# An expert kernel of 224 blocks: a transpose moved one step later, expert numbers loaded eight at a time, four buffers for output rows

## The chip, the core and the metric

The kernel runs on one core of a Trainium2 chip. A core has five engines, each with its own instruction stream: PE (TensorE, matrix products and transposes; PEld is its weight load), DVE (VectorE), ACT (ScalarE), POOL (GpSimd) and SP (SyncE, which here only starts DMAs). Each engine takes its instructions in the order in which the program lists them; a wait on a semaphore holds the instruction that carries it and all behind it on that engine. The metric is the device time of one execution in microseconds (us); lower is better.

## The reference

A transformer block with adaptive layer norm over x of 8 x 512 x 256, in float32:

```python
h = layernorm(x) * (1 + ca) + sa
x = x + ga * (h + causal_attention(h))
h = layernorm(x) * (1 + cb) + sb
x = x + gb * (routed(h) + shared(h))
# routed: 32 experts, 6 chosen per token by sigmoid scores (4 of 8 groups first), weights normalised, x 2.5
#   expert(h) = (silu(h @ gate.T) * (h @ up.T)) @ down.T,   inner size 128
# shared: the same form with inner size 256, for all tokens
```

## The kernel before

**First part (to about 322 us).** Eight batches of 512 tokens pass through norm, attention, second norm, routing and the shared expert. DVE works out the chosen experts and a place for each of the 6 copies of a token; POOL scatters the rows (256 values, 16-bit places, 32 weights) to DRAM with indirect DMAs, sorted by expert. A table of 224 blocks of 128 rows is built from the counts; each block has one expert.

**Expert part (about 322 to 763 us).** `run_blocks` goes through the 224 blocks in "turns" of eight (XG = 8). Each engine has its own list of stages and a list of skews: in step r a stage with skew s works on block r - s. The stages of a block are:

- SP `load_rows` (L486): 128 rows from DRAM into one of eight buffers; for block i it waits until block i - 8 is transposed and its DVE product is done.
- PE `turn_rows` (L829, two transposes), ACT `copy_rows` (L1025, PSUM to SBUF).
- PE `up` (L840, gate and up projection, four matmul instructions), ACT `silu` (L1031) on the gate half.
- DVE `load_expert` (L1426, one register), `read_dest` (L1436, output places), `hidden` (L1445, product of silu, row weight and up half).
- PE `turn_hidden` (L852, transpose of that product), ACT `copy_hidden` (L1037), PE `down` (L873, two matmul instructions whose stationary operand is the copy).
- ACT `copy_out` (L1045), POOL `scatter_outputs` (L584, indirect DMA to `y_dram`).

The skews set the order. Before, PE has `[turn_rows, up, load_expert, turn_hidden, down]` with `[0, 1, 0, 2, 3]`; ACT has `[copy_rows, silu, copy_hidden, copy_out]` with `[0, 1, 2, 3]`; DVE has 1 for all. The first four turns are written out (HEAD) and carry, `between` the blocks, what is left of batch 7: its ranks and places, its shared expert, the second half of the table. From turn 16 on (block 128) the finished tokens are summed `in_turn`: two tiles of 128 tokens per turn, each a load of 768 KB by SP (L506, into `shared` and `ga_all`, at steps 3 and 6 of a turn), then five DVE operations (L1509, L1515, L1521, L1528, L1534) and a store by ACT. This covers 24 of 32 tiles.

**End.** When all outputs are in DRAM, SP loads the last 8 tiles into `gu_s` (L514); PE adds four of the six rows of a token (L884), DVE the rest (L1567 to L1580), ACT stores.

Of the kernel before, what the change touches and what calls it, by code (L numbers as in the profile page):

```python
# [5 lines left out]
P = 128  # L6
ALU = mybir.AluOpType
# [16 lines left out]
XG = 8  # L24
YT = 8
PE_ROWS = 4


def build_adaln_block(nc, x, wT, gateT, bias, guT, dnT, sguT, sdnT, cT, wmod, out):
# [20 lines left out]
    HEAD, PAD_TURN, PADS = 4, 2, 4  # L50
    TABLE_AT, TABLE_TURNED = 13, 29
    RANKS_AT, PIECES_AT = 1, 5
# [10 lines left out]
    with ExitStack() as ctx:  # L63
        def sb(name, shape, dt=F32):
            return ctx.enter_context(nc.sbuf_tensor(name, shape, dt))

        def sem(name):
            return ctx.enter_context(nc.semaphore(name))
# [54 lines left out]
        h = [sb(f"h{p}", [P, NT, D]) for p in (0, 1)]  # L123
        rows = [sb(f"rows{p}", [P, NT, ROW]) for p in (0, 1)]
        hT = sb("hT", [P, KD, S])
# [6 lines left out]
        th = sb("th", [P, S])  # L132
        sh = sb("sh", [P, KI, S])
        esig = sb("esig", [P, NT, E])
# [48 lines left out]
        piece = h2T[:, 1, S - D:S]  # L183
        row_bufs = [rows[0][:].rearrange("p t r -> p (t r)")[:, D * j:D * (j + 1)] for j in range(TILES)]
        total = row_bufs
        yb = [h[n // NT][:, n % NT, :] for n in range(XG)]
# [104 lines left out]
        y_scattered = [sem(f"y_scattered{n}") for n in range(XG)]  # L291
        y_loaded = [sem(f"y_loaded{k}") for k in range(YT)]
        tile_loaded = [sem(f"tile_loaded{j}") for j in range(TILES)]
        tile_free = [sem(f"tile_free{j}") for j in range(TILES)]
        tile_halved = sem("tile_halved")
# [89 lines left out]


        yt_place = gu_s[:].rearrange("p k e n -> p (k e n)")
# [3 lines left out]
        LEFT = NT * SUMMED  # L391
        assert B * NT - LEFT == YT

# [7 lines left out]

        yt_early = [shared[:], ga_all[:, 2:8, :].rearrange("p b d -> p (b d)")]
        assert TOP_K * D == KD * 2 * SI + KI * D and B >= 8

# [10 lines left out]
        def _(sp):  # L415
# [79 lines left out]
            def load_tile(b, half, k):  # L495
                if k not in (3, 6):
                    return
                j = (3, 6).index(k)
                if j == 0:

                    for n in range(XG):
                        sp.wait_ge(y_scattered[n], 16 * (HALF_TURNS * b + half + FIRST_SUM - 2))
                        apart(sp)
                sp.wait_ge(tile_free[j], HALF_TURNS * b + half + 1)
                apart(sp)
                sp.dma_start(yt_early[j], outputs_of(NT * b + TILES * half + j)).then_inc(tile_loaded[j], 16)  # L506
# [88 lines left out]
        def _(pe):  # L595
# [262 lines left out]
            def down(i, q, n, at):  # L858
# [12 lines left out]
                if isinstance(i, int) and 0 <= i - PIECES_AT < NT:  # L871
# [4 lines left out]

            run_blocks(pe, [turn_rows, up, load_expert, turn_hidden, down], [0, 1, 0, 2, 3], HEAD,
                       later=lambda: pe.wait_ge(table_loaded, 2))
# [11 lines left out]
        def _(act):  # L890
# [162 lines left out]

            run_blocks(act, [copy_rows, silu, copy_hidden, copy_out], [0, 1, 2, 3], 1, in_turn=store_sums)

# [8 lines left out]
        def _(dve):  # L1064
# [350 lines left out]

            choose_groups(B - 1, lambda: share(B - 1, 0))
            share(B - 1, 1, to=4)
            choose_experts(B - 1, (B - 1) % 2)
            dve.wait_ge(table_loaded, 1)
            for j in range(TILES):  # L1420
                dve.sem_inc(tile_free[j], 1)

            expert_reg = [dve.alloc_register(f"dve_expert{n}") for n in range(XG)]

            def load_expert(i, q, n, at):
                dve.reg_load(expert_reg[n], expert_row[0:1, bass.ds(i, 1)])  # L1426

            def read_dest(i, q, n, at):

                e = dve.snap(expert_reg[n], min_val=0, max_val=E - 1)  # L1430
                dve.wait_ge(xg_loaded[n], 16 * (q + 1))
                apart(dve)
                if not (isinstance(i, int) and i < XG):
                    dve.wait_ge(y_scattered[n], 16 * q)
                    apart(dve)
                v.tensor_scalar(dest[n][:], xg[n][:, DEST:WEIGHT].bitcast(I16)[:, bass.ds(e, 1)], -1.0, None, ALU.add  # L1436
                                ).then_inc(dest_ready, 1)

            def hidden(i, q, n, at):
                e = dve.snap(expert_reg[n], min_val=0, max_val=E - 1)  # L1440
# [45 lines left out]
            def last_batch(r):  # L1486

                if r == RANKS_AT + 3:
# [5 lines left out]
                elif r == RANKS_AT + 4:  # L1494
                    place(B - 1, (B - 1) % 2)
                elif 0 <= r - PIECES_AT - 4 < NT:
                    gate_piece(r - PIECES_AT - 4)
                elif r >= TABLE_AT:
                    second_table(r - TABLE_AT)
                if r == TABLE_TURNED + 2:  # L1500
                    take_table(2, bank[4 + (TABLE_TURNED + 1) % 2], range(1, NH + 1), FULL, BLOCKS)

            def sum_tiles(b, half, k):

                def halve(j):
                    dve.wait_ge(tile_loaded[j], 16 * (HALF_TURNS * b + half + 1))
                    apart(dve)
                    some = TOP_K // 2 * D
                    v.tensor_tensor(yt_early[j][:, 0:some], yt_early[j][:, 0:some], yt_early[j][:, some:2 * some], ALU.add  # L1509
                                    ).then_inc(tile_halved, 1)  # L1510

                def pair(j):
                    dve.wait_ge(tile_halved, NT * b + (TILES * half + j + 1))
                    apart(dve)
                    v.tensor_tensor(yt_early[j][:, 0:D], yt_early[j][:, 0:D], yt_early[j][:, D:2 * D], ALU.add  # L1515
                                    ).then_inc(tile_paired, 1)

                def finish(j):
                    dve.wait_ge(tile_paired, NT * b + (TILES * half + j + 1))
                    apart(dve)  # L1520
                    v.tensor_tensor(total[j], yt_early[j][:, 0:D], yt_early[j][:, 2 * D:3 * D], ALU.add  # L1521
                                    ).then_inc(tile_summed, 1)
                    dve.sem_inc(tile_free[j], 1)

                def gate(j):
                    dve.wait_ge(tile_summed, NT * b + (TILES * half + j + 1))
                    apart(dve)
                    v.tensor_tensor(total[j], total[j], tile_of(gb_all, 0, b), ALU.mult).then_inc(tile_gated, 1)  # L1528

                def add_x(j):  # L1530
                    dve.wait_ge(tile_gated, NT * b + (TILES * half + j + 1))
                    apart(dve)
                    tile = tile_of(xs, 0, NT * b + (TILES * half + j))
                    v.tensor_tensor(tile, tile, total[j], ALU.add).then_inc(out_ready, 1)  # L1534

                if k == 0:
                    halve(0)
                elif k == 1:
                    pair(0)
                    finish(0)  # L1540
                elif k == 2:
                    halve(1)
                elif k == 3:
                    gate(0)
                    pair(1)
                elif k == 4:
                    add_x(0)
                    finish(1)
                elif k == 5:
                    gate(1)  # L1550
                elif k == 6:
                    add_x(1)
# [55 lines left out]
```

## Time and profile before

| | |
|---|---|
| median of 3 runs | 794.96 us (786.87 to 797.72) |
| profiled execution | 790.49 us, span 788.7 us |
| busy share of the span | PE 89%, DVE 53%, POOL 53%, ACT 48% |
| granted clock of TensorE, mean | 0.981 |
| longest lines of the chain that ended last | L840 16%, L873 9%, load of `ga_all` from `y_dram` 8% |

Busy shares are averages over stretches with different limits, so the stretches are read apart. In a timeline, a row gives the start, the length, the engine, the line, the operation, the tiles and a count; in brackets stands how long the engine was idle before, and what released it. The ends of matmuls are modelled: one matmul's length overlaps the start of the next, so the pace of PE is read from starts.

### The profile page before, as it was taken

The numbers are of one execution on the slowest core, as the hardware profiler recorded it, in microseconds if no ns is written. First come the engines' busy times: TensorE is split into PE (matmuls) and PEld (weight loads), VectorE is DVE, ScalarE is ACT, GpSimd is POOL, SyncE is SP. The second block draws the span as 40 slices with busy tenths as digits, with TensorE's granted clock in tenths as the row PEclk, the third lists the DMA queues.
The fourth block names the chain that finished last, engine by engine and source line by source line (L and its number), as shares of the span: only waits on it lengthen the run. The fifth ranks groups of instructions, "written<-read, shape, count | busy, mean of one in ns | idle before, by whom it ended". The sixth has DMA issues, their size and how long they took to land.

```text
span 788.7 us, 19489 instructions
## 1 busy us (share of the span) xinstructions
PE 699.9 (89%) x3422; PEld 523.3 (66%) x3423; DVE 415.8 (53%) x1471; ACT 380.6 (48%) x1179; POOL 414.6 (53%) x437
## 2 busy tenths in 40 slices
PE   3979989898999986879899999999999988898947
PEld 2655757566666664667587878888766666676736
DVE  3357686868686878445432223233355455555525
ACT  2254444343434342335566666666655555555520
POOL 1000657574747574736577776566644554455530
PEclk9999999999999999799999999999999999999989
DMA  4598222232323233846577785556777877677527
GB/s 162 174 360 261 99 92 112 89 125 80 120 84 121 85 122 111 288 120 198 174 239 254 239 258 175 175 171 186 239 240 245 270 250 251 217 245 241 187 101 286
DMA packets 85195, 146.78 MB, mean 186 GB/s; under 512 B 13827, under 2 KB 67485, under 8 KB 84896
## 3 DMA queue, kind: packets, MB, share of 16 engines
q1 hardware_dynamic: 60576, 87.02, 35.1%
q0 software_dynamic: 19968, 55.09, 19.0%
q10 hardware_dynamic: 4608, 4.20, 1.6%
q8 instruction: 15, 0.25, 0.1%
q14 instruction: 28, 0.23, 0.1%
HBM read 81.85 MB, written 68.59 MB: 191 GB/s over the span
## 4 chain that ended last, share of the span: by engine, by line
PE 57%; DMA 10%; DVE 10%; issue 6%; ACT 5%; DVEq 2%; SPq 1%; ACTq 1%; POOL 0%; POOLq 0%
PE bank L840 16%; PE bank L873 9%; DMA ga_all<-y_dram 8%; PE bank L680 6%; PE bank L829 4%; PE bank L745 3%; PE bank L687 3%; ACT dn_s L899 3%; PE bank L852 3%; PE bank L647 3%; PE bank L637 3%; PE bank L884 2%; PE bank L803 2%; PE bank L721 2%; DVE h2T L1445 2%
## 5 line engine op out<-in xcount | busy, mean ns | idle before, releaser
L584 POOL DMA_INDIRECT y_dram<-h,place x224 | 224.1, 1001 | 169.5 <-ACT h L1045 69.9
L555 POOL DMA_INDIRECT sorted_dram<-rows,pos x192 | 187.1, 975 | 177.4 <-issue 131.0
L840 PE MATMUL bank<-gu_s,V 128*128 x896 | 232.8, 383 | 6.2 <-ACT V L1025 6.2
L840 PEld LDWEIGHTS bank<-gu_s,V 128*128 128x128 f32 x896 | 153.5, 191 | 20.6 <-issue 8.9
L873 PE MATMUL bank<-dn_s,h2T 128*128 x448 | 142.5, 400 | 0.1
L1045 ACT COPY h<-bank 128x256 f32<-128x256 f32 x224 | 83.7, 374 | 71.0 <-PE bank L873 69.8
L1031 ACT ACTIVATE h2T<-bank 128x128 f32<-128x128 f32 x224 | 62.2, 277 | 70.0 <-PE bank L840 69.1
L1025 ACT COPY V<-bank 128x256 f32<-128x256 f32 x224 | 84.9, 379 | 16.5 <-PE bank L840 10.4
L873 PEld LDWEIGHTS bank<-dn_s,h2T 128*128 128x128 f32 x448 | 67.8, 190 | 24.1 <-issue 5.1
L852 PE MATMUL bank<-ident,h2T 128*128 128x128 f32 x224 | 63.8, 285 | 20.2 <-DVE h2T L1445 19.6
L1037 ACT COPY h2T<-bank 128x128 f32<-128x128 f32 x224 | 58.7, 262 | 21.2 <-PE bank L852 20.7
L852 PEld LDWEIGHTS bank<-ident,h2T 128*128 128x128 f32 x224 | 31.4, 140 | 45.9 <-DVE h2T L1445 39.2
L680 PE MATMUL bank<-h2T,shared 128*128 128x512 f32 x128 | 58.9, 604 | 2.9 <-DVE sh L1224 2.9
L745 PE MATMUL bank<-V,dn_s 128*128 128x256 f32 x160 | 41.9, 402 | 11.7 <-ACT dn_s L982 11.7
L1445 DVE SCALAR_TENSOR_TENSOR h2T<-h2T,hT,bank 128x128 f32<-128x128 f32 x84 | 29.2, 347 | 34.1 <-ACT h2T L1031 25.1
L1445 DVE SCALAR_TENSOR_TENSOR h2T<-h2T,KT,bank 128x128 f32<-128x128 f32 x84 | 29.2, 347 | 34.1 <-ACT h2T L1031 24.0
L899 ACT ACTIVATE dn_s<-xs,shift,rs_y 128x256 f32<-128x256 f32 (+1 forms) x64 | 33.1, 592 | 23.6 <-DVE shift L1105 23.6
L745 PEld LDWEIGHTS bank<-V,dn_s 128*128 128x128 f32 x160 | 29.7, 198 | 21.2 <-ACT dn_s L982 13.3
L680 PEld LDWEIGHTS bank<-h2T,shared 128*128 128x128 f32 x128 | 23.5, 194 | 29.6 <-issue 23.9
L721 PE MATMUL bank<-KT,hT 128*128 128x128 f32 (+3 forms) x128 | 39.9, 441 | 0.0
L974 ACT ACTIVATE dn_s<-bank,negmax 128x128 f32<-128x128 f32 (+3 forms) x32 | 16.9, 534 | 42.2 <-DVE negmax L1335 42.2
L1436 DVE TENSOR_SCALAR place<-KT 128x1 int32 x84 | 12.9, 154 | 39.4 <-issue 34.8
(183 smaller groups left out, 977.4 us busy)
## 6 DMA issues: line engine op xcount, KB each, us to landing
hT<-sorted_dram SPq DMA_DIRECT2D x84, 152.0 KB
KT<-sorted_dram SPq DMA_DIRECT2D x84, 152.0 KB
shared<-y_dram SPq DMA_DIRECT2D x12, 768.0 KB
ga_all<-y_dram SPq DMA_DIRECT2D x12, 768.0 KB
gu_s<-guT SPq DMA_DIRECT2D x2, 4096.0 KB, 28.4
gu_s<-y_dram SPq DMA_DIRECT2D x8, 768.0 KB, 9.3
sorted_dram<-pad SPq DMA_DIRECT2D x33, 152.0 KB
V<-sorted_dram SPq DMA_DIRECT2D x28, 152.0 KB
```

The source lines that it names most:

```text
L555: g.indirect_dma_start(out=sorted_dram[:, :], out_offset=bass.IndirectOffsetOnAxis(ap=pos[p][:, t, j:j + 1].bitcast(U32), axis=0), in_=row ...
L584: g.indirect_dma_start(out=y_dram[:, :], out_offset=bass.IndirectOffsetOnAxis(ap=dest[n][:, 0:1].bitcast(U32), axis=0), in_=yb[n], in_offs ...
L680: last = mm(bank[to + n][:], sgu_s[:, k, SI * n + P * c:SI * n + P * (c + 1)], h2T[:, k, :], start=(k == 0), stop=(k == KD - 1))
L745: last = mm(attended_in(i)[:, 0:D], pT_s[i % 2][:, P * j:P * (j + 1)], V[:, j, :], start=(j == 0), stop=(j == i))
L840: last = mm(bank[2 + n % 2][:, 0:2 * I], xgT[n % 2][:, P * k:P * (k + 1)], gu_s[:, k, bass.ds(e, 1), :].rearrange("p a n -> p (a n)"), sta ...
L852: nc.tensor.transpose(bank[4 + n % 2][:, 0:P], hs[n % 2], ident[:]).then_inc(hs_turned, 1)
L873: mm(bank[6 + n % 2][:, 0:D], hsT[n % 2], dn_s[:, bass.ds(e, 1), :].rearrange("p a n -> p (a n)"), start=True, stop=True).then_inc(y_mm, 1)
L1025: copy(xgT[n % 2], bank[n % 2][:, 0:D]).then_inc(xgT_ready, 1)
L1031: a(sg[n % 2], bank[2 + n % 2][:, 0:I], ACT.Silu).then_inc(silu_ready, 1)
L1037: copy(hsT[n % 2], bank[4 + n % 2][:, 0:P]).then_inc(hsT_ready, 1)
L1045: copy(yb[n], bank[6 + n % 2][:, 0:D]).then_inc(y_ready, 1)
L1445: v.scalar_tensor_tensor(out=hs[n % 2], in0=sg[n % 2], scalar=xg[n][:, bass.ds(WEIGHT + e, 1)], in1=bank[2 + n % 2][:, I:2 * I], op0=ALU.m ...
```

## The change

1. PE's list becomes `[turn_rows, turn_hidden, up, load_expert, down]` with `[0, 3, 1, 0, 3]`: the transpose of the product is done one step later and stands ahead of `up`. ACT keeps its list; `copy_hidden` gets skew 3.
2. DVE loads the eight expert numbers of a turn with one instruction at the turn's start in place of one load per block; its skews become 0, and what is done `between` blocks and `in_turn` moves with them by one block.
3. The row buffers and the shared expert's hidden values lie in one area `late`, which serves as third and fourth buffer for output rows. SP asks for both tiles of a turn at step 1, behind one wait for the scatters.
4. Tiles 24 to 27 are loaded behind SP's last row load, once 25 turns are scattered; DVE sums them after its last block, ACT stores them. The end has 4 tiles in place of 8.
5. After the last batch DVE chooses the experts before it works on the shared expert's hidden values.

```diff
-            run_blocks(pe, [turn_rows, up, load_expert, turn_hidden, down], [0, 1, 0, 2, 3], HEAD,
+            run_blocks(pe, [turn_rows, turn_hidden, up, load_expert, down], [0, 3, 1, 0, 3], HEAD,
...
-            run_blocks(act, [copy_rows, silu, copy_hidden, copy_out], [0, 1, 2, 3], 1, in_turn=store_sums)
+            run_blocks(act, [copy_rows, silu, copy_hidden, copy_out], [0, 1, 3, 3], 1, in_turn=store_sums)
+            for j in range(NT):
+                act.wait_ge(out_ready, NT * SUMMED + j + 1)
+                store_tile(act, NT * SUMMED + j)
...
-            run_blocks(dve, [load_expert, read_dest, hidden], [1, 1, 1], HEAD, later=second_table_there,
-                       between=last_batch, in_turn=sum_tiles)
+            run_blocks(dve, [read_dest, hidden], [0, 0], HEAD, experts_of_turn, second_table_there, last_batch, sum_tiles)
+
+            for step in (halve, pair_up, finish, gate_tile, add_tile):
+                for j in range(NT):
+                    step(SUMMED, j)
...
-            choose_groups(B - 1, lambda: share(B - 1, 0))
+            choose_groups(B - 1)
+            choose_experts(B - 1, (B - 1) % 2)
+            share(B - 1, 0)
             share(B - 1, 1, to=4)
-            choose_experts(B - 1, (B - 1) % 2)
...
             def load_tile(b, half, k):
-                if k not in (3, 6):
+                if k != 1:
                     return
-                j = (3, 6).index(k)
-                if j == 0:
-
-                    for n in range(XG):
-                        sp.wait_ge(y_scattered[n], 16 * (HALF_TURNS * b + half + FIRST_SUM - 2))
-                        apart(sp)
-                sp.wait_ge(tile_free[j], HALF_TURNS * b + half + 1)
-                apart(sp)
-                sp.dma_start(yt_early[j], outputs_of(NT * b + TILES * half + j)).then_inc(tile_loaded[j], 16)
+
+                for n in range(XG):
+                    sp.wait_ge(y_scattered[n], 16 * (HALF_TURNS * b + half + FIRST_SUM - 2))
+                    apart(sp)
+                for j in range(TILES * half, TILES * (half + 1)):
+                    sp.wait_ge(tile_summed, NT * b + j + 1)
+                    apart(sp)
+                    sp.dma_start(yt_early[j], outputs_of(NT * b + j)).then_inc(tile_loaded[j], 16)
...
+            for n in range(XG):
+                sp.wait_ge(y_scattered[n], 16 * (done_by(SUMMED) // XG))
+            for j in range(NT):
+                sp.wait_ge(tile_summed, NT * SUMMED + j + 1)
+                sp.dma_start(yt_early[j], outputs_of(NT * SUMMED + j)).then_inc(tile_loaded[j], 16)
```

One step on PE in the written-out turns, before (L829 transposes the rows, L840 is `up`, L852 `turn_hidden`, L873 `down`):

```order
L829 MATMUL bank<-ident,KT 128x128 [waits xg_loaded4]
L829 MATMUL bank<-ident,KT 128x128
L840 ISA [waits xgT_ready]
L840 MATMUL bank<-gu_s,V 128x256
L840 ISA
L840 MATMUL bank<-gu_s,V 128x256
L823 TENSOR_LOAD ga_all
L852 MATMUL bank<-ident,h2T 128x128 [waits hs_ready]
L873 ISA [waits y_ready,hsT_ready]
L873 MATMUL bank<-dn_s,h2T 128x256
```

The same step in the changed kernel, whose lines are numbered a little higher:

```order
L835 MATMUL bank<-ident,KT 128x128 [waits xg_loaded4]
L835 MATMUL bank<-ident,KT 128x128
L858 MATMUL bank<-ident,h2T 128x128 [waits hs_ready]
L846 ISA [waits xgT_ready]
L846 MATMUL bank<-gu_s,V 128x256
L846 ISA
L846 MATMUL bank<-gu_s,V 128x256
L829 TENSOR_LOAD ga_all
L879 ISA [waits y_ready,hsT_ready]
L879 MATMUL bank<-dn_s,h2T 128x256
```

The transpose L858 (before L852) has moved ahead of `up`; `down` now takes the block whose transpose stands in the same step, where before it took the one of the step before.

One step on ACT, before (`copy_rows`, `silu`, `copy_hidden`, `copy_out`):

```order
L1022 REGISTER_ALU
L1025 COPY V<-bank 128x256 [waits gu_mm,xg_turned]
L1031 ACTIVATE h2T<-bank 128x128 [waits hs_ready,gu_mm]
L1037 COPY h2T<-bank 128x128 [waits y_mm,hs_turned]
L1045 COPY h<-bank 128x256 [waits y_mm,y_scattered6]
```

And in the changed kernel:

```order
L1028 REGISTER_ALU
L1031 COPY V<-bank 128x256 [waits gu_mm,xg_turned]
L1037 ACTIVATE h2T<-bank 128x128 [waits hs_ready,gu_mm]
L1043 COPY h2T<-bank 128x128 [waits y_mm,hs_turned]
L1051 COPY h<-bank 128x256 [waits y_mm,y_scattered7]
```

The order on ACT is the same as before; only the block that `copy_hidden` works on is another.

## Rows read from the trace of the kernel before

**Rows 1.** Windows, all engines: start:end, length, busy (count), PEclk, DMA share, GB/s.
```profile
404.30:565.00 160.70, 159.52 (x859) 131.00 (x859) 47.77 (x191) 104.45 (x382) 108.51 (x111) 1.00 0.66 209
565.00:757.00 192.00, 175.44 (x863) 131.63 (x861) 102.20 (x312) 105.53 (x384) 98.13 (x97) 1.00 0.71 232
```

**Rows 2.** Windows of L1445 alone (one per block), DVE busy and count.
```profile
337.60:404.30 66.70, 11.11 (x32) 0.97 0.55 176
404.30:565.00 160.70, 32.98 (x95) 1.00 0.66 209
565.00:757.00 192.00, 33.32 (x96) 1.00 0.71 232
```

**Rows 3.** Timeline of one step in the first half, PE and ACT.
```profile
559.85 0.38 PE L829 MATMUL bank<-ident,V 128*128 128x128 f32 x2
...
560.07 1.03 PE L840 MATMUL bank<-gu_s,V 128*128 x4
...
560.94 0.27 PE L852 MATMUL bank<-ident,h2T 128*128 128x128 f32 x1
...
561.05 0.60 PE L873 MATMUL bank<-dn_s,h2T 128*128 x2
...
561.14 0.28 ACT L1031 ACTIVATE h2T<-bank 128x128 f32<-128x128 f32 x1 [0.34 <-PE bank L840]
...
561.31 0.26 ACT L1037 COPY h2T<-bank 128x128 f32<-128x128 f32 x1
...
561.48 0.38 PE L829 MATMUL bank<-ident,th 128*128 128x128 f32 x2
```

**Rows 4.** Timeline behind a wait of PE, in the written-out turns.
```profile
373.67 0.69 PE L873 MATMUL bank<-dn_s,h2T 128*128 x2
...
374.20 0.38 PE L829 MATMUL bank<-ident,KT 128*128 128x128 f32 x2
```

**Rows 5.** Groups by line: busy, mean ns, idle before and releaser.
```profile
L852 PE MATMUL bank<-ident,h2T 128*128 128x128 f32 x224 | 63.8, 285 | 20.2 <-DVE h2T L1445 19.6
L1509 DVE TENSOR_TENSOR ga_all<-ga_all 128x768 f32<-128x768 f32 x12 | 11.5, 958 | 15.3 <-DMA ga_all<-y_dram 15.3
```

**Rows 6.** Timeline of the last blocks.
```profile
757.10 0.35 DVE L1445 SCALAR_TENSOR_TENSOR h2T<-h2T,th,bank 128x128 f32<-128x128 f32 x1 [1.16 <-ACT h2T L1031]
...
757.86 0.27 ACT L1037 COPY h2T<-bank 128x128 f32<-128x128 f32 x1 [0.60 <-PE bank L852]
...
758.26 0.30 PEld L873 LDWEIGHTS bank<-dn_s,h2T 128*128 128x128 f32 x2 [0.18 <-issue]
```

**Rows 7.** Timeline ahead of the first block's product, DVE.
```profile
323.89 0.29 DVE L1139 TENSOR_TENSOR routing<-routing,bias_s 128x128 f32<-128x128 f32 x1
...
330.29 0.28 DVE L1142 TENSOR_REDUCE gs<-routing 128x32 f32<-128x128 f32 x1
...
337.69 0.35 DVE L1445 SCALAR_TENSOR_TENSOR h2T<-h2T,hT,bank 128x128 f32<-128x128 f32 x1 [0.18 <-issue]
```

**Rows 8.** Timeline of the end: loads of the last tiles, sums of tiles 4 and 8.
```profile
763.36 4.29 SPq L514 DMA_DIRECT2D gu_s<-y_dram  x8
...
767.76 0.42 DVE L1567 TENSOR_TENSOR gu_s<-gu_s 128x256 f32<-128x256 f32 x1 [10.32 <-DMA gu_s<-y_dram]
...
777.30 0.42 DVE L1572 TENSOR_TENSOR gu_s<-bank,gu_s 128x256 f32<-128x256 f32 x1 [0.30 <-PE bank L884]
...
784.20 0.42 DVE L1572 TENSOR_TENSOR gu_s<-bank,gu_s 128x256 f32<-128x256 f32 x1 [0.64 <-PE bank L884]
```

**Rows 9.** Chain that ended last, one load of a tile in the second half (start, length).
```profile
628.69 7.97 DMA ga_all<-y_dram
```

**Rows 10.** Windows of 4 us, PE alone: busy (count), PEclk, DMA share, GB/s.
```profile
312.00:316.00 4.00, 0.25 (x1) 0.50 1.00 343
372.00:376.00 4.00, 2.98 (x14) 1.00 0.44 147
```

More of the change, by code:

```diff
@@ L24 @@
 XG = 8
-YT = 8
 PE_ROWS = 4
@@ L50, in build_adaln_block @@
     HEAD, PAD_TURN, PADS = 4, 2, 4
-    TABLE_AT, TABLE_TURNED = 13, 29
+    TABLE_AT, TABLE_TURNED = 13, 27
     RANKS_AT, PIECES_AT = 1, 5
@@ L123, in build_adaln_block @@
         h = [sb(f"h{p}", [P, NT, D]) for p in (0, 1)]
-        rows = [sb(f"rows{p}", [P, NT, ROW]) for p in (0, 1)]
+        late = sb("late", [P, 2 * NT * ROW + KI * S])
+        rows = [late[:, NT * ROW * p:NT * ROW * (p + 1)].rearrange("p (t r) -> p t r", t=NT) for p in (0, 1)]
+        sh = late[:, 2 * NT * ROW:].rearrange("p (k s) -> p k s", k=KI)
         hT = sb("hT", [P, KD, S])
@@ L132, in build_adaln_block @@
         th = sb("th", [P, S])
-        sh = sb("sh", [P, KI, S])
         esig = sb("esig", [P, NT, E])
@@ L183, in build_adaln_block @@
         piece = h2T[:, 1, S - D:S]
-        row_bufs = [rows[0][:].rearrange("p t r -> p (t r)")[:, D * j:D * (j + 1)] for j in range(TILES)]
-        total = row_bufs
+        total = [routing[:, D * j:D * (j + 1)] for j in range(NT)]
         yb = [h[n // NT][:, n % NT, :] for n in range(XG)]
@@ L291, in build_adaln_block @@
         y_scattered = [sem(f"y_scattered{n}") for n in range(XG)]
-        y_loaded = [sem(f"y_loaded{k}") for k in range(YT)]
-        tile_loaded = [sem(f"tile_loaded{j}") for j in range(TILES)]
-        tile_free = [sem(f"tile_free{j}") for j in range(TILES)]
+        y_loaded = [sem(f"y_loaded{k}") for k in range(NT)]
+        tile_loaded = [sem(f"tile_loaded{j}") for j in range(NT)]
         tile_halved = sem("tile_halved")
@@ L384, in tile_of @@
             return buf[:, bass.ds(NT * b + i, 1), :].rearrange("p a d -> p (a d)")
+        YT = NT
         yt_place = gu_s[:].rearrange("p k e n -> p (k e n)")
@@ L389, in build_adaln_block @@
         y_row = [[t[:, D * j:D * (j + 1)] for j in range(TOP_K)] for t in yt]
-        LEFT = NT * SUMMED
-        assert B * NT - LEFT == YT
+        LEFT = NT * (SUMMED + 1)
+        assert SUMMED == B - 2 and YT == B * NT - LEFT
         def run_tiles(eng, stages):
@@ L399, in run_tiles @@
                         stage(LEFT + k - s, k - s)
-        yt_early = [shared[:], ga_all[:, 2:8, :].rearrange("p b d -> p (b d)")]
-        assert TOP_K * D == KD * 2 * SI + KI * D and B >= 8
+        ROWS_OF = TOP_K * D
+        yt_early = [shared[:], ga_all[:, 2:8, :].rearrange("p b d -> p (b d)"), late[:, 0:ROWS_OF],
+                    late[:, ROWS_OF:2 * ROWS_OF]]
+        assert ROWS_OF == KD * 2 * SI + KI * D and B >= 8 and 2 * ROWS_OF <= 2 * NT * ROW + KI * S
         def outputs_of(n):
@@ L1413, in _, with experts_of_turn @@
             run_batches(dve, front, attention)
-            choose_groups(B - 1, lambda: share(B - 1, 0))
+            choose_groups(B - 1)
+            choose_experts(B - 1, (B - 1) % 2)
+            share(B - 1, 0)
             share(B - 1, 1, to=4)
-            choose_experts(B - 1, (B - 1) % 2)
             dve.wait_ge(table_loaded, 1)
[L1420 to L1426, printed above, removed]
+            dve.sem_inc(tile_summed, NT)
+            expert = {}
+            def experts_of_turn(q):
+                _, regs = nc.values_load_multi_w_load_instructions(
+                    expert_row[0:1, bass.ds(q * XG, XG)], (mybir.EngineType.DVE,), min_val=0, max_val=E - 1,
+                    skip_runtime_bounds_check_because="an entry's number modulo E")
+                expert.update(enumerate(regs))
             def read_dest(i, q, n, at):
-                e = dve.snap(expert_reg[n], min_val=0, max_val=E - 1)
+                e = dve.snap(expert[n], min_val=0, max_val=E - 1)
                 dve.wait_ge(xg_loaded[n], 16 * (q + 1))
@@ L1439, in hidden @@
             def hidden(i, q, n, at):
-                e = dve.snap(expert_reg[n], min_val=0, max_val=E - 1)
+                e = dve.snap(expert[n], min_val=0, max_val=E - 1)
                 dve.wait_ge(silu_ready, i + 1)
@@ L1486, in last_batch @@
             def last_batch(r):
-                if r == RANKS_AT + 3:
+                if r == RANKS_AT + 2:
                     rest = bank[6 + RANKS_AT % 2][:, D:2 * D]
@@ L1493, in last_batch @@
                     v.tensor_copy(base_i[:], hist[:, B, :]).then_inc(base_ready, 1)
-                elif r == RANKS_AT + 4:
+                elif r == RANKS_AT + 3:
                     place(B - 1, (B - 1) % 2)
-                elif 0 <= r - PIECES_AT - 4 < NT:
-                    gate_piece(r - PIECES_AT - 4)
+                elif 0 <= r - PIECES_AT - 3 < NT:
+                    gate_piece(r - PIECES_AT - 3)
                 elif r >= TABLE_AT:
                     second_table(r - TABLE_AT)
-                if r == TABLE_TURNED + 2:
+                if r == TABLE_TURNED + 1:
@@ L1501, in last_batch @@
                     take_table(2, bank[4 + (TABLE_TURNED + 1) % 2], range(1, NH + 1), FULL, BLOCKS)
-            def sum_tiles(b, half, k):
[L1505 to L1534, printed above, removed]
@@ new lines, in halve, with pair_up @@
+            def halve(b, j):
+                dve.wait_ge(tile_loaded[j], 16 * (b + 1))
+                apart(dve)
+                some = TOP_K // 2 * D
+                v.tensor_tensor(yt_early[j][:, 0:some], yt_early[j][:, 0:some], yt_early[j][:, some:2 * some], ALU.add
+                                ).then_inc(tile_halved, 1)
+            def pair_up(b, j):
+                dve.wait_ge(tile_halved, NT * b + j + 1)
+                apart(dve)
+                v.tensor_tensor(yt_early[j][:, 0:D], yt_early[j][:, 0:D], yt_early[j][:, D:2 * D], ALU.add
+                                ).then_inc(tile_paired, 1)
@@ new lines, in finish, with gate_tile @@
+            def finish(b, j):
+                dve.wait_ge(tile_paired, NT * b + j + 1)
+                apart(dve)
+                v.tensor_tensor(total[j], yt_early[j][:, 0:D], yt_early[j][:, 2 * D:3 * D], ALU.add
+                                ).then_inc(tile_summed, 1)
+            def gate_tile(b, j):
+                dve.wait_ge(tile_summed, NT * (b + 1) + j + 1)
+                apart(dve)
+                v.tensor_tensor(total[j], total[j], tile_of(gb_all, 0, b), ALU.mult).then_inc(tile_gated, 1)
@@ L1536, in sum_tiles, with add_tile @@
+            def add_tile(b, j):
+                dve.wait_ge(tile_gated, NT * b + j + 1)
+                apart(dve)
+                tile = tile_of(xs, 0, NT * b + j)
+                v.tensor_tensor(tile, tile, total[j], ALU.add).then_inc(out_ready, 1)
+            def sum_tiles(b, half, k):
+                one, two = TILES * half, TILES * half + 1
                 if k == 0:
-                    halve(0)
+                    halve(b, one)
                 elif k == 1:
-                    pair(0)
@@ L1540, in sum_tiles @@
-                    finish(0)
+                    pair_up(b, one)
+                    finish(b, one)
                 elif k == 2:
-                    halve(1)
+                    halve(b, two)
                 elif k == 3:
-                    gate(0)
-                    pair(1)
+                    gate_tile(b, one)
+                    pair_up(b, two)
                 elif k == 4:
-                    add_x(0)
-                    finish(1)
+                    add_tile(b, one)
+                    finish(b, two)
@@ L1549, in sum_tiles @@
                 elif k == 5:
-                    gate(1)
+                    gate_tile(b, two)
                 elif k == 6:
-                    add_x(1)
+                    add_tile(b, two)
             def second_table_there():
```

## The prediction, made before the changed kernel was run

> **What bounds the kernel now.** I read the kernel by stretches first. The change touches only what lies behind 322 us, so I asked for windows of the expert part. In the first half of the blocks PE is busy 159.52 of 160.70 us; in the second half, where finished tiles are summed beside the blocks, 175.44 of 192.00 [rows 1]. The product on DVE runs once per block, so its counts give the pace: 32 blocks in 66.7 us (2.08 us each) in the written-out turns, 95 in 160.7 (1.69) in the first half, 96 in 192.0 (2.00) in the second [rows 2]. Together that is 419.4 us for 223 steps.
>
> Next I read one step row by row [rows 3]. From start to start PE takes 0.22 us for the transposes of the rows (559.85 to 560.07), 0.87 for `up` (to 560.94), 0.11 for `turn_hidden` (to 561.05) and 0.43 for `down` (to 561.48): 1.63 us with no gap. The first half is this step with little added. Where the pace is worse, PE stands at `turn_hidden`: over the kernel it waited 19.6 us there for DVE's product [rows 5], and DVE for its part waited 15.3 us for the loads of output tiles. So one would like to give `turn_hidden` more time, and the change does that.
>
> **What the moved transpose costs.** The reader is to see in rows 3 where ACT's work lies. `silu` starts at 561.14, just behind the modelled end of `up` (560.07 + 1.03 = 561.10), and the copy of the transposed product follows it at 561.31. Before, this copy serves the `down` of the next step, so PE never waits for it: `down` starts at 561.05, ahead of both. In the changed order the transpose and the `down` of one block stand in the same step, with `up` between them. One might expect the copy to be made under `up`. But on ACT the copy still stands behind `silu`, and `silu` waits for the very `up` that stands ahead of this `down` on PE. So `down` now waits for: end of `up`, `silu`, copy. Behind `down`, PE holds the next transposes and the next `up`, so all of PE stops, once per block, and every engine follows.
>
> The new step, term by term: transposes 0.22, `turn_hidden` 0.11, `up` to its last start-to-start 0.87 [rows 3]; then 0.16 to its modelled end (1.03 - 0.87), 0.04 to `silu`, 0.17 from `silu` to the copy, 0.26 for the copy [rows 3]; then 0.13 until PE loads the copied weights, as at the last blocks, where a copy ends at 757.86 + 0.27 = 758.13 and the load starts at 758.26 [rows 6]; then `down` to the next step 0.53, the value behind a wait (373.67 to 374.20 [rows 4]) and not 0.43, since the weights are the copied tile and cannot be loaded ahead. Sum 2.49 us. Bounds: with all hand-overs at nothing and 0.43 for `down` it is 2.22; with another 0.09 for hand-overs and the 0.06 that the first half's 1.69 lies above the dense 1.63, 2.64. I take 2.49, since each hand-over has its own row.
>
> The block steps: 223 x 2.49 = 555.3. Four written-out steps also have four matmuls of the shared expert inside `down`, behind its wait, as long as an `up` (0.87): 3.5. So 558.8 against 419.4, **+139.4 us**: +17 in the written-out turns, +76 in the first half, +47 in the second, where the wait for DVE (2.00 against 1.63) goes and the new one takes its place.
>
> **The other parts.** *DVE's loads and skews.* 224 register loads become 28. DVE has 2.49 us per block and two steps between the product and its transpose; the longest operation beside it takes 0.96 [rows 5]. Nothing to gain, because PE no longer waits for DVE. If the new stall were absent, this would be the gain (first rival). *Experts chosen first.* After 323.89 + 0.29 DVE idles until 330.29 [rows 7], held by the shared expert; the choice of groups and experts now fills that. The first product, at 337.69, comes earlier by 0 to 6.1 us. I take 2.4, since the shared expert's second half and the load of expert numbers still come ahead of it. *Drain.* Before, the last `down` loads its weights 1.16 us behind the start of the last product (757.10, 758.26 [rows 6]). Now the last product starts as that step's `down` is released, and two steps without `up` follow, each with transpose, copy and `down` in series: about 3.2 us, so **+2.0**. *End.* Four tiles fewer: the sum of the fourth is taken at 777.30, of the eighth at 784.20 [rows 8], so **-6.9**. The four early tiles cost DVE 4 x 0.96 [rows 5] and 16 x 0.42 [rows 8] = 10.6 us at most, begun at the last product. From there to the first late tile it was 767.76 - 757.10 = 10.7 before [rows 6, 8] and is 12.7 with the longer drain: hidden. Without that cover each us over would be lost whole. *SP.* Both tiles of a turn are asked for at step 1, behind a wait for scatters that end a step or two later; queued behind it are six row loads that PE needs 6 to 9 steps later (15 us or more). A tile takes 7.97 us in one of the longer cases [rows 9]. I count nothing; see the third rival.
>
> **Sum:** 139.4 - 2.4 + 2.0 - 6.9 = +132. The profiled execution has 790.49 us, so 922.6. The median of the runs shown is 794.96, 4.5 above it; against the median it is 927. I give 925.
>
> **The rivals.**
>
> *1. Faster: the copy is done under `up`.* If the copy left ACT ahead of `silu`, `down` would find its weights ready, the transpose would find the product ready, and all 223 steps would take 1.63: 363.5 + 3.5 against 419.4, that is -52; with start and end -61, so 729. For it: the 20.2 us at L852 [rows 5] and the second half's 2.00. It decides by one point: whether the copy runs before `up` has ended. Against it: in the new order on ACT the copy stands behind `silu` in every step, and in rows 3 `silu` starts behind the end of `up`. Chance 0.05.
>
> *2. The clock falls.* PE would rest some 0.6 us in every 2.49, all the way. The clock did fall, to 0.50 (1.2 of 2.4 GHz), where PE was busy 0.25 of 4 us; it stayed at 1.00 where PE had its wait in every step and was busy 2.98 of 4 us [rows 10]. The new step keeps PE busy about three quarters, like the second. The Trainium skill ("TensorE: Matmul & The Clock Gate", section "A second HAM failure mode: psum-queue depth-cycling") tells of a kernel whose short, frequent rests between groups of matmuls made the clock swing between its levels; by that rule it would happen here, and the second window speaks against it. At the low level PE's 1.89 us of the step double: 4.38 a step, +421 us on the forecast if throughout, 1,135 if half the time. Chance 0.05.
>
> *3. Row loads late.* The two tile loads together take 8 us or more, and the row loads of that turn queue behind them. If PE needs the rows before they land, each of the 12 turns loses some 2 us: +24, so 949. For it: tile loads of 7.97 us each beside the blocks. Against it: the slower step gives 15 us of room. Chance 0.07.
>
> *4. No change that can be measured*, from the new wait being much shorter than I think: below 2.04 a step (0.45 us less on each of 223 steps, then about 822) it would still be slower, so this needs 1.97 or less, about 806 us. Chance 0.03.
>
> **How the numbers follow.** The forecast has 0.80. Its own bounds are 2.22 and 2.64 a step, 865 and 958; the low one needs hand-overs that cost nothing, which no row shows, so I begin at 2.33 (890). The range goes to 958 and takes in the third rival. Faster by over 2%, about what a measurement can tell, is the first rival, 0.05; within 2% 0.03; slower 0.92.
>
> **What would show it.** In the changed profile, L858 should hardly wait for DVE; L879 should wait in nearly every step for ACT's copy L1043, some 0.6 us; the products' starts should lie 2.5 us apart in both halves; PE's busy share in the block part should fall to about three quarters at a clock near 1.00; the last sums on PE should be 32 instructions instead of 64. A copy that starts before `silu` of its step, or products 1.6 to 2.0 us apart, would make me wrong.

## The result and the profile after

The changed kernel takes 943.06 us (median of 4 runs, 941.55 to 945.27) against 792.6 for the kernel before in the same measurement: ratio 1.1903, 95% interval 1.181 to 1.1995. The forecast was 925, within 890 to 958, and slower at 0.92. The span of the profiled execution is 939.8 us, 151.1 more than before.

The pace of the blocks, again by windows of the product alone (now L1457, lines being shifted), answers to [rows 2]:

```profile
334.00:413.40 79.40, 11.12 (x32) 1.00 0.50 159
413.40:658.80 245.40, 33.33 (x96) 1.00 0.44 140
658.80:910.60 251.80, 32.99 (x95) 1.00 0.56 184
```

Per block that is 2.48, 2.56 and 2.65 us, where it was 2.08, 1.69 and 2.00. (These windows are cut close behind a product, so the first lacks some 2 us of its last step and the third has them too many; from product to product the three stretches take 81.4, 245.5 and 249.7 us, 2.54, 2.56 and 2.63 a block.) The clock column stays at 1.00 in all three. The same two long stretches with all engines answer to [rows 1] (PE, PEld, DVE, ACT, POOL):

```profile
413.40:658.80 245.40, 183.59 (x865) 128.18 (x864) 48.08 (x192) 104.86 (x384) 108.29 (x111) 1.00 0.44 140
658.80:910.60 251.80, 181.87 (x862) 127.86 (x860) 95.45 (x311) 103.52 (x383) 94.26 (x96) 1.00 0.56 184
```

PE is busy 75% and 72% and no other engine comes near: nobody is full, they wait for one another in a ring. The timeline of one step shows the ring and answers to [rows 3] (`up` is now L846, `silu` L1037, `copy_hidden` L1043, `down` L879, the transposes L835 and L858):

```profile
562.07 0.27 PE L858 MATMUL bank<-ident,h2T 128*128 128x128 f32 x1
...
562.18 1.03 PE L846 MATMUL bank<-gu_s,V 128*128 x4
...
563.25 0.28 ACT L1037 ACTIVATE h2T<-bank 128x128 f32<-128x128 f32 x1 [0.44 <-PE bank L846]
...
563.42 0.26 ACT L1043 COPY h2T<-bank 128x128 f32<-128x128 f32 x1
563.79 0.35 DVE L1457 SCALAR_TENSOR_TENSOR h2T<-h2T,hT,bank 128x128 f32<-128x128 f32 x1 [1.86 <-ACT h2T L1037]
563.81 0.30 PEld L879 LDWEIGHTS bank<-dn_s,h2T 128*128 128x128 f32 x2 [1.01 <-issue]
563.82 0.69 PE L879 MATMUL bank<-dn_s,h2T 128*128 x2 [0.61 <-ACT h2T L1043]
...
564.35 0.38 PE L835 MATMUL bank<-ident,KT 128*128 128x128 f32 x2
...
564.57 0.27 PE L858 MATMUL bank<-ident,h2T 128*128 128x128 f32 x1
...
564.68 1.03 PE L846 MATMUL bank<-gu_s,V 128*128 x4
```

From `up` to `up` 2.50 us (562.18 to 564.68). Read down the rows: `up` ends at 563.21, `silu` starts 0.04 later, the copy 0.17 after that, the weights of `down` are loaded 0.13 behind the copy's end. The bracket at L879 names the releaser: ACT's L1043, 0.61 us. The groups by line sum this up and answer to [rows 5]:

```profile
L879 PE MATMUL bank<-dn_s,h2T 128*128 x448 | 155.8, 429 | 148.8 <-ACT h2T L1043 148.8
...
L858 PE MATMUL bank<-ident,h2T 128*128 128x128 f32 x224 | 61.3, 274 | 0.1
L1043 ACT COPY h2T<-bank 128x128 f32<-128x128 f32 x224 | 58.2, 260 | 0.0
```

The wait that the change removed is gone (20.2 us at the transpose before, 0.1 now). In its place PE waits 148.8 us for a copy that itself never waits for its input: in the step above the transpose L858 ends at 562.34, and the copy starts only at 563.42, because it stands behind `silu`.

### The profile page after: what moved, and what is told of

The parts are those of the page before. It is cut to its first block, busy times and chain, and to the rows that moved or that the text cites. A ratio compares the mean times of both kernels' runs of the same rounds, so it can differ in the third digit from the quotient of the medians.

```text
span 939.8 us, 18873 instructions
## 1 busy us (share of the span) xinstructions
PE 722.9 (77%) x3390; PEld 506.6 (54%) x3391; DVE 412.4 (44%) x1475; ACT 377.2 (40%) x1179; POOL 416.4 (44%) x437
## 4 chain that ended last, share of the span: by engine, by line
PE 64%; ACT 11%; issue 10%; DVE 5%; ACTq 2%; DMA 1%; DVEq 0%; POOL 0%; POOLq 0%; SPq 0%
PE bank L846 20%; PE bank L879 16%; ACT h2T L1043 6%; PE bank L686 5%; PE bank L835 5%; PE bank L693 3%; PE bank L858 2%; PE bank L751 2%; ACT dn_s L905 2%; PE bank L653 2%; PE bank L643 2%; PE bank L809 1%; PE bank L727 1%; ACTq L411 1%; ACT h2T L1037 1%
## 5 line engine op out<-in xcount | busy, mean ns | idle before, releaser
L879 PE MATMUL bank<-dn_s,h2T 128*128 x448 | 155.8, 429 | 148.8 <-ACT h2T L1043 148.8
L561 POOL DMA_INDIRECT sorted_dram<-late,pos x192 | 188.0, 979 | 175.9 <-issue 133.5
L846 PE MATMUL bank<-gu_s,V 128*128 x896 | 232.4, 382 | 0.7 <-ACT V L1031 0.7
L879 PEld LDWEIGHTS bank<-dn_s,h2T 128*128 128x128 f32 x448 | 67.1, 188 | 236.0 <-issue 235.8
L846 PEld LDWEIGHTS bank<-gu_s,V 128*128 128x128 f32 x896 | 152.7, 190 | 14.4 <-issue 0.9
L1037 ACT ACTIVATE h2T<-bank 128x128 f32<-128x128 f32 x224 | 62.2, 278 | 93.4 <-PE bank L846 93.4
L1457 DVE SCALAR_TENSOR_TENSOR h2T<-h2T,KT,bank 128x128 f32<-128x128 f32 x84 | 29.2, 347 | 135.2 <-ACT h2T L1037 135.1
L1457 DVE SCALAR_TENSOR_TENSOR h2T<-h2T,hT,bank 128x128 f32<-128x128 f32 x84 | 29.2, 347 | 111.7 <-ACT h2T L1037 111.4
L858 PE MATMUL bank<-ident,h2T 128*128 128x128 f32 x224 | 61.3, 274 | 0.1
L1043 ACT COPY h2T<-bank 128x128 f32<-128x128 f32 x224 | 58.2, 260 | 0.0
L751 PE MATMUL bank<-V,dn_s 128*128 128x256 f32 x160 | 40.2, 390 | 11.7 <-ACT dn_s L988 11.7
L1457 DVE SCALAR_TENSOR_TENSOR h2T<-h2T,th,bank 128x128 f32<-128x128 f32 x28 | 9.7, 347 | 64.4 <-ACT h2T L1037 64.4
L835 PE MATMUL bank<-ident,hT 128*128 128x128 f32 x168 | 32.4, 276 | 0.0
```

The costliest lines, as they stand in the source:

```text
L561: g.indirect_dma_start(out=sorted_dram[:, :], out_offset=bass.IndirectOffsetOnAxis(ap=pos[p][:, t, j:j + 1].bitcast(U32), axis=0), in_=row ...
L751: last = mm(attended_in(i)[:, 0:D], pT_s[i % 2][:, P * j:P * (j + 1)], V[:, j, :], start=(j == 0), stop=(j == i))
L835: last = nc.tensor.transpose(bank[n % 2][:, P * k:P * (k + 1)], xg[n][:, P * k:P * (k + 1)], ident[:])
L846: last = mm(bank[2 + n % 2][:, 0:2 * I], xgT[n % 2][:, P * k:P * (k + 1)], gu_s[:, k, bass.ds(e, 1), :].rearrange("p a n -> p (a n)"), sta ...
L858: nc.tensor.transpose(bank[4 + n % 2][:, 0:P], hs[n % 2], ident[:]).then_inc(hs_turned, 1)
L879: mm(bank[6 + n % 2][:, 0:D], hsT[n % 2], dn_s[:, bass.ds(e, 1), :].rearrange("p a n -> p (a n)"), start=True, stop=True).then_inc(y_mm, 1)
```

## The experiments

All times are medians; ratios are to the kernel before, run on the same chip in the same measurement.

**e1: the copy ahead of `silu`.** Only ACT's order changes.

```diff
-[copy_rows, silu, copy_hidden, copy_out], [0, 1, 3, 3]
+[copy_rows, copy_hidden, silu, copy_out], [0, 3, 1, 3]
```

> The changed kernel with one thing different: on ACT the copy of the transposed product stands ahead of silu in each step. Theory (PE stands still because the copy waits behind silu, and silu behind up): the wait at down goes, since the copy can run under up; the step falls from 2.50 us to about 1.63 in the first half; in the second half, where DVE no longer holds PE either, 1.63 to 1.8; total 735 to 765 us, below the kernel before. Rival (the loss comes from the tile loads, the row loads or the engines' extra work, and the order on ACT matters little): 900 us or more.

Measured: 796.42 us, ratio 1.0067 (1.0038 to 1.0097). 147 of the 150 us go with the place of one operation in ACT's list, so the wait behind `silu` is the loss. But the expected 735 to 765 were missed: the plain step is 1.79 us, not 1.63. The timeline shows what is left:

```profile
503.58 0.69 PE L879 MATMUL bank<-dn_s,h2T 128*128 x2
...
504.42 0.37 ACT L1051 COPY h<-bank 128x256 f32<-128x256 f32 x1 [0.57 <-PE bank L879]
...
504.68 0.38 ACT L1031 COPY V<-bank 128x256 f32<-128x256 f32 x1
...
504.95 0.28 ACT L1043 COPY h2T<-bank 128x128 f32<-128x128 f32 x1
...
505.36 0.30 PEld L879 LDWEIGHTS bank<-dn_s,h2T 128*128 128x128 f32 x2 [0.30 <-issue]
```

A second ring: `copy_out` waits for `down`, `copy_rows` and the copy stand behind `copy_out`, and the next `down` waits for the copy: 503.58 to 505.37, 1.79 us. I had overlooked it, since I had only asked whether the copy runs before `up` ends. (Turns take 14.9 us in the first half and 16.1 in the second, more than 8 x 1.79 = 14.3, so the turns' ends cost something beside this ring.)

**e5: the copy as ACT's first operation**, directly behind `copy_out`.

```diff
-[copy_rows, silu, copy_hidden, copy_out], [0, 1, 3, 3]
+[copy_hidden, copy_rows, silu, copy_out], [3, 0, 1, 3]
```

> The changed kernel with the copy of the transposed product as the first of ACT's four operations in a step (copy_hidden, copy_rows, silu, copy_out). With the copy second (behind copy_rows) the total was 796 us, not the 735 to 765 expected: the step is 1.79 us in both halves. Theory: there is still a ring through ACT, from down over copy_out (0.84 us behind down's start), copy_rows (0.27 behind it) and the copy (0.27 + 0.28) with 0.13 until the weights are loaded: 1.79. With the copy directly behind copy_out the ring is 1.5 us, shorter than PE's 1.63; a step of 1.63 and a total of 755 to 768 us. Rival: 1.79 comes from the weights of down, which are not loaded ahead when the copy is fresh, whatever ACT's order: 1.75 to 1.8 us a step and 790 to 797 us.

Measured: 760.05 us, ratio 0.9606 (0.9537 to 0.9675): faster than before. The first half (96 blocks in 161.50 us, 1.68 each) is back at PE's own pace; the weights of `down` were not the reason:

```profile
392.50:554.00 161.50, 33.38 (x96) 1.00 0.66 212
554.00:727.30 173.30, 33.04 (x95) 1.00 0.81 273
```

**e2: the transpose back in its old place, the rest of the change kept.**

```diff
-            run_blocks(pe, [turn_rows, turn_hidden, up, load_expert, down], [0, 3, 1, 0, 3], HEAD,
+            run_blocks(pe, [turn_rows, up, load_expert, turn_hidden, down], [0, 1, 0, 2, 3], HEAD,
...
-[copy_rows, silu, copy_hidden, copy_out], [0, 1, 3, 3]
+[copy_rows, silu, copy_hidden, copy_out], [0, 1, 2, 3]
```

> The changed kernel with the transpose back where it was (two steps behind the rows, behind up; its copy one step ahead of its down), all other parts of the change kept. Theory: without the moved transpose there is no loss; the first half runs at 1.6 to 1.7 us a block, the second at 1.8 to 2.0, the shorter end saves some 5 us; 765 to 795 us. Rival (loads of tiles, the four buffers or the sums at the end cost much of the 150 us): above 810 us.

Measured: 755.13 us, ratio 0.9563 (0.951 to 0.9616). The span is 752.4: all other parts together save 36.3 us, the moved transpose then costs 187.4. Better than the range: the second half takes 1.81 us a block, against 2.00 before. PE now waits 3.3 us in all for DVE's product at the transpose, against 19.6 before, which is a part of it. Of the 36.3 us some 7 lie in the written-out turns, 19 in the second half and 7 from the loads of the last tiles on; which part of the change gives the first two was not tested apart.

```profile
394.10:556.00 161.90, 33.38 (x96) 1.00 0.67 209
556.00:727.60 171.60, 32.97 (x95) 1.00 0.81 276
```

**e3: the moved transpose alone**, in the kernel before.

```diff
-    TABLE_AT, TABLE_TURNED = 13, 29
+    TABLE_AT, TABLE_TURNED = 13, 27
...
-            run_blocks(pe, [turn_rows, up, load_expert, turn_hidden, down], [0, 1, 0, 2, 3], HEAD,
+            run_blocks(pe, [turn_rows, turn_hidden, up, load_expert, down], [0, 3, 1, 0, 3], HEAD,
...
-[copy_rows, silu, copy_hidden, copy_out], [0, 1, 2, 3]
+[copy_rows, silu, copy_hidden, copy_out], [0, 1, 3, 3]
```

> The kernel before with the moved transpose and nothing else of the change (the table is turned at block 27, since the transposes of the written-out turns now end earlier). Theory: 2.5 us a block in both halves, and the old end and the old loads: 935 to 955 us. Rival: 800 to 850 us, if the other parts carry the loss.

Measured: 952.64 us, ratio 1.2051 (1.1978 to 1.2124), as expected. In this regime the rest of the change is worth only some 10 us (943 against 952; the two intervals just overlap), where it is worth 35 with the old transpose: its relief of DVE is lost as long as PE waits for ACT anyway. By the windows the two halves take 245.20 and 252.00 us here, and 245.40 and 251.80 in the changed kernel.

```profile
422.90:668.10 245.20, 33.34 (x96) 1.00 0.44 138
668.10:920.10 252.00, 33.00 (x95) 1.00 0.56 174
```

**e4: the two stores of a turn in two steps**, in the changed kernel.

```diff
-                if k == XG - 1:
-                    for j in range(TILES):
+                if k >= XG - TILES:
+                    for j in [k - (XG - TILES)]:
```

> The changed kernel with the two stores of a turn issued by ACT in two steps (6 and 7) in place of both in step 7. The part of the loss that the forecast missed lies at the turns' ends: 20.45 us a turn in the first half against 8 x 2.50 = 20.0, and 21.1 in the second. Theory: in the second half 0.6 us a turn comes from ACT, which issues two stores (1.03 us) between copy_out and silu, while silu is on the path; one store fits into ACT's pause, so a turn falls to about 20.5 and the total by 5 to 8 us. Rival: the 1.1 us are the loop's jump alone, and nothing changes (within 2 us).

Measured: 932.61 us, ratio 1.1806 (1.1742 to 1.187). The second half's 95 blocks now take 243.90 us in place of 251.80, 7.9 less:

```profile
416.00:661.60 245.60, 33.34 (x96) 1.00 0.45 140
661.60:905.50 243.90, 33.00 (x95) 1.00 0.58 190
```

The span falls by 8.1 us, but that this is nearly the same is chance: the first product comes 2.6 us later in this execution, and the part behind the last product is 3.0 us shorter (26.1 against 29.1), since the last scatter takes 1.04 us and not 4.19 (see the last section).

What it removed stands in the changed kernel's timeline of ACT at a turn's end: two stores (1.03 us) ahead of `copy_rows` and `silu`, so that `silu` starts 0.78 us behind the end of `up` (887.70 + 1.03), where 0.04 is normal.

```profile
887.68 0.37 ACT L1051 COPY h<-bank 128x256 f32<-128x256 f32 x1 [0.97 <-PE bank L879]
888.01 1.03 ACTq L411 DMA_DIRECT2D out<-xs  x2
889.24 0.37 ACT L1031 COPY V<-bank 128x256 f32<-128x256 f32 x1 [1.19 <-PE bank L846]
889.51 0.28 ACT L1037 ACTIVATE h2T<-bank 128x128 f32<-128x128 f32 x1
```

**e6 and e8: the same split of the stores** in e2 and in e5.

> As e2_old_turn (755 us), and the two stores of a turn issued in two steps of ACT. Its turns with sums take 14.3 us against 13.3 without; of the difference the step with both stores has 0.9. Theory: 745 to 750 us. Rival: no difference (within 2 us), when the wait is for DVE's sums and not for ACT.

> As e5_copy_ahead, and the two stores of a turn issued in two steps of ACT (6 and 7). Theory: the two stores in one step cost 0.5 to 0.9 us a turn over twelve turns also here: 6 to 10 us below e5_copy_ahead. Rival: no difference (within 2 us).

Measured: 755.66 us (ratio 0.9523, 0.9457 to 0.9589) and 760.17 (0.9593, 0.9529 to 0.9658): no difference to e2 and e5, so both expectations fell. With the stores split, the second one meets a wait. The rows of e6 show it: it is issued only at 645.69, when DVE's last addition of the turn (behind the product at 644.74, ending at 645.43) has been made, and `copy_rows` comes 0.85 behind that.

```profile
644.72 0.37 ACT L1051 COPY h<-bank 128x256 f32<-128x256 f32 x1
...
645.01 0.42 DVE L1543 TENSOR_TENSOR xs<-xs,routing 128x256 f32 x1
...
645.69 0.35 ACTq L411 DMA_DIRECT2D out<-xs  x1
...
646.54 0.37 ACT L1031 COPY V<-bank 128x256 f32<-128x256 f32 x1 [1.44 <-PE bank L846]
```

In e5 that wait is not there, whatever the bracket in its rows says: the addition ends at 624.39, and the two stores take 1.04 us from 624.03 on, as long as the two at 888.01 in the changed kernel (1.03), where the last addition had ended at 887.50. ACT's next operation comes 1.57 us behind the start of `copy_out`. So the split put a wait where an issue had been.

```profile
623.69 0.37 ACT L1051 COPY h<-bank 128x256 f32<-128x256 f32 x1 [0.26 <-PE bank L879]
...
623.97 0.42 DVE L1543 TENSOR_TENSOR xs<-xs,routing 128x256 f32 x1
...
624.03 1.04 ACTq L411 DMA_DIRECT2D out<-xs  x2
...
625.26 0.27 ACT L1043 COPY h2T<-bank 128x128 f32<-128x128 f32 x1 [1.20 <-DVE xs L1543]
```

**e9: half of the stores a turn later**, in e5.

```diff
+                if half == 1 and k in (1, 2):
+                    store(k - 1)
+                if half == 1 and k == XG - 1:
+                    store(2)
+                    store(3)
```

> As e5_copy_ahead (760 us), but ACT issues the stores of a block's first two tiles in steps 1 and 2 of the next turn; those of the other two stay in step 7. Splitting the stores over steps 6 and 7 changed nothing in e8_ahead_apart and e6_old_turn_apart; their traces show ACT waiting there for DVE's last addition, which stands behind the product. Theory: the turns with sums take 14.5 us against 13.2 because ACT waits for DVE in step 7 (2.69 us against 1.63); where the stores come a turn later that step falls to about 1.9, so every second turn gets 0.7 to 1.0 us shorter, 4 to 6 us in all: 754 to 756 us. Rival (the loop's jump or the loads of tiles make the longer step): all turns stay at 14.3 to 14.6 and the total at 760.

Measured: 753.05 us, ratio 0.9527 (0.9476 to 0.9577). By the starts of L1458 in its trace (the product; one line was added) the turns alternate, 15.0 us with stores at the end and 13.4 without, where e5 has 14.2 to 14.8 throughout. Where no store stands at the turn's end, ACT's next operation comes 0.30 us behind the start of `copy_out`:

```profile
623.24 0.37 ACT L1051 COPY h<-bank 128x256 f32<-128x256 f32 x1 [0.26 <-PE bank L879]
...
623.54 0.27 ACT L1043 COPY h2T<-bank 128x128 f32<-128x128 f32 x1
```

So the stores in ACT's list at the turn's end make these turns longer; every turn has the tile loads, so they are not the reason, and the loop's jump, which in this part comes behind every second turn, makes only some 0.3 us of it, the difference between e5's turns with and without it. That ACT waits there for DVE, as the expectation has it for e5, the rows above do not bear out. A pair of turns gains about 0.5 us only, because the turn with all four stores got longer, and the second half as a whole 2.6 us, not 4 to 6. The profiled executions differ by 6.6 us; 4.1 of them lie behind the last product, where e5's last scatter took 4.25 us and this one's 1.04. So the total, below the expected 754 to 756, did not come about as expected. e2, e5, e6, e8 and e9 all beat both kernels, by 4 to 5% against the one before; their intervals overlap, so none of them is shown to be the best.

**e7: no early sums.**

```diff
-            for step in (halve, pair_up, finish, gate_tile, add_tile):
-                for j in range(NT):
-                    step(SUMMED, j)
+            for j in range(NT):
+                dve.wait_ge(tile_loaded[j], 16 * (SUMMED + 1))
+            dve.sem_inc(out_ready, NT)
```

> The changed kernel without the 20 operations by which DVE sums tiles 24 to 27 behind its last block: those four tiles are stored without the experts' part. Theory: the last scatter on POOL took 4.19 us (0.98 elsewhere) because these operations ran on DVE at the same time; without them it takes 1.0 to 1.3 and the span is 2.5 to 3.5 us shorter (936 to 937.5 against 939.8). Rival: POOL is slow there for another reason (the clock of the end, the stores): still 3 to 4 us, the span within 1 us.

Measured (a single execution): 939.62 us, span 937.9. The last scatter takes 0.98 us, and the last loads are asked for 8.4 us behind the last product (910.32 to 918.74) in place of 11.5. So the sums do hold up the scatter in the changed kernel. The span misses the expected 936 to 937.5: of the 3.1 us 1.5 are left at the end, because the sums on PE then take 10.22 us and not 8.68 (see the last section); another 0.4 come from an earlier first product. Nor does the last scatter take 4 us wherever these sums run: it takes 1.04 us in e4 with the same sums.

## Why the prediction was right, point by point

- *The new wait.* Right, to its place, releaser and size: 2.49 us a step foretold, 2.50 measured, 0.6 us at `down` foretold, 0.61 measured. The terms are found again one by one in the step shown above (0.04 to `silu`, 0.17 to the copy, 0.26 for it, 0.13 to the weights, 0.53 for `down`), so the agreement is not luck. e1 and e3 show it from both sides.
- *Block steps, 223 x 2.49 + 3.5 = 558.8 us.* Measured 576.6 from first to last product, 17.8 more. This is the term that was mis-sized: I took each step as the clean one. From product to product the written-out turns took 81.4 us against 83.2 foretold (the first steps run ahead, no block being in `down` yet), the first half 245.5 against 239.0, the second 249.7 against 236.6. A turn takes 20.45 us in the first half in place of 8 x 2.49 = 19.9, and 21.1 in the second. The second half's excess is the two stores on ACT (e4: back to 20.4). The 0.5 us of every turn lies in the first steps behind the loop's jump, where L879 to L879 is 2.84 to 2.94 and 2.59. The jump was not tested apart, but two readings speak for it: in the second and third turn, written out on PE and DVE, the same steps take 2.57 and 2.50, and in the second half, where a jump comes only after every second turn, the turns alternate between 20.9 and 21.2 us. With a dense PE little of it is seen (13.1 us for 8 x 1.63 = 13.0 in the shortest turns before).
- *DVE's loads and skews,* nothing: right while PE waits for ACT, as e3's halves show. *Experts first,* -2.4: the first product comes at 334.2, -3.5. Of that 2.1 us belong to the change: from DVE's addition of `bias_s` for the last batch to the first product it is 11.7 us against 13.8. The other 1.4 lie ahead of it, in the first part, where executions differ by more (in e1, with the same first part, the first product comes at 339.0).
- *Drain,* +2.0: from the last product to the loads of the last tiles 11.5 us against 6.3 before, +5.2. The two steps in series are +2.1, as foretold (the last `down` loads its weights 3.28 us behind the start of the last product, 1.16 before). I named the cover of DVE's early sums as hidden by time, and so it was for DVE itself; that they could hold up POOL was missing (the other 3.1 us, e7). In e4, with the same sums, it is 8.0 us in place of 11.5.
- *End,* -6.9: 17.6 us from those loads to the end against 25.3, -7.7.
- The sum: 157.2 - 3.5 + 5.2 - 7.7 = 151.2, the 151.1 of the spans.
- *First rival* (copy under `up`, 729): fell, by the ordering on ACT as argued. e1 shows in addition that my condition was not enough: with the copy ahead of `silu` it was 796, and only e5 came to PE's pace, at 760. The 729 also left out what each turn's end costs, which e5's second half shows (1.82 us a block against 1.68).
- *Second rival* (the clock): fell. With PE resting 0.6 us in every 2.5 for 575 us, the granted clock was 1.00 throughout. The Trainium skill's page "TensorE: Matmul & The Clock Gate" (section "A second HAM failure mode: psum-queue depth-cycling") tells of a kernel whose clock swung under short, frequent rests; this trace shows no swing.
- *Third rival* (row loads late): fell; PE's L835 waits 0.0 us for DMA in the groups by line, of which one reads:

```profile
L835 PE MATMUL bank<-ident,hT 128*128 128x128 f32 x168 | 32.4, 276 | 0.0
```

- *Fourth rival* (no change): fell; it needed a step of 1.97 us or less, and the step is 2.50.

## What to carry to other kernels

When a stage is moved in a software pipeline, check each engine that it passes: more distance on one engine (PE here) is worth nothing if another engine's list (ACT) puts the work behind something that depends on the same step. Follow the ring through every in-order queue, from an operation back to itself one step later, and add its rows; the longest ring is the step, and the next longest is what remains when it is cut (2.50, then 1.79, then PE's own 1.63). Small fixed costs in the list of an engine that lies on the ring are paid in every turn: to move one of two stores on ACT to another step gave 0.65 us a turn here (e4). Beside a dense PE the loop's jump hardly shows, but the stores do: 15.0 us for a turn that has them at its end and 13.4 for one that has not (e9), some 0.3 us of it the jump.

## What was not expected of the hardware

POOL's indirect DMA can be slowed by DVE's work on float32 tiles. In the changed kernel the last scatters run beside the 20 early operations, additions and products:

```profile
912.82 1.75 POOL L590 DMA_INDIRECT y_dram<-h,place  x1 [2.01 <-ACT h L1051]
...
914.88 1.24 POOL L590 DMA_INDIRECT y_dram<-h,place  x1 [0.30 <-issue]
...
916.61 4.19 POOL L590 DMA_INDIRECT y_dram<-h,place  x1 [0.50 <-issue]
```

and without these sums (e7):

```profile
912.42 0.98 POOL L590 DMA_INDIRECT y_dram<-h,place  x1 [2.01 <-ACT h L1051]
914.13 0.98 POOL L590 DMA_INDIRECT y_dram<-h,place  x1 [0.72 <-issue]
916.16 0.98 POOL L590 DMA_INDIRECT y_dram<-h,place  x1 [1.05 <-ACT h L1051]
```

How much it is, is not steady. In e4 the same operations run beside the last three scatters, and the last takes 1.04 us:

```profile
907.74 1.75 POOL L590 DMA_INDIRECT y_dram<-h,place  x1 [1.36 <-ACT h L1051]
909.80 1.23 POOL L590 DMA_INDIRECT y_dram<-h,place  x1 [0.30 <-issue]
911.34 1.04 POOL L590 DMA_INDIRECT y_dram<-h,place  x1 [0.30 <-issue]
```

Of the eight traces with early sums three have a last scatter of over 4 us (the changed kernel, e1, e5), the other five one of 1.04 to 1.23 us. What decides between the two stays open.

The Trainium skill ("SBUF — State Buffer", section "🔬 SBUF: two separate sides") says that a DMA issued by GpSimd seems blocked while VectorE runs an operation in a 2-port mode, since GpSimd then cannot write the descriptors. These runs show the slowing beside additions and products of two float32 tiles; they do not show by what mechanism.

The clock rose late at the end of e7. PE had rested since about 915; its sums began at 923.08, at 0.50 of the clock (1.2 GHz), and it was granted more only in the window from 928:

```profile
924.00:928.00 4.00, 4.00 (x11) 3.05 (x10) 1.18 (x3) 0.00 (x0) 0.00 (x0) 0.50 0.92 375
928.00:932.00 4.00, 4.00 (x17) 3.41 (x16) 1.48 (x5) 0.00 (x0) 0.00 (x0) 0.84 0.02 8
```

In the changed kernel PE's sums began 3.5 us later, at 926.55, and the clock rose in the same window:

```profile
928.00:932.00 4.00, 4.00 (x16) 3.41 (x15) 1.36 (x4) 0.00 (x0) 0.00 (x0) 0.80 0.79 330
```

So more of the sums ran at the lower level in e7, and the 32 instructions took 10.22 us there and 8.68 in the changed kernel: part of what an earlier start gains is lost again.
